# Expert items multiplied in fp32 instead of split f32r, with addresses, weight loads and item groups reordered

## The diff under test

It does four things.

1. The item products are single fp32 matmuls: `item_hT`, `item_aT` and `cT` are fp32 copies made by ScalarE, and the low parts of the items and of `ctx` on VectorE are gone. The MLP products stay split.
2. The addresses of the 11 items (expert column, tile) are computed once into registers on each engine, after the code is loaded, and not at each use. VectorE and ScalarE do this ahead of the first statistics and the copies of `cT`.
3. The weight loads are cut in three: pair 0 first, pairs 1 to 3 after gather 3, pairs 4 to 7 at the end behind the down weights; the scales are cut in two.
4. The order of the item stage is written out. The transposes of the first gate/up weights and the decoding of pair 1 and of the first down weights move into it. `item_in(5)` stays ahead of the first MLP product; `item_out(4)` ends the stage; `transpose_a(5)` and `item_out(5)` go between the products of MLP pair 0.

```diff
-                    mm = products(ps_z[s % 2][:, c * D:(c + 1) * D],
-                                  [(hT_hi[:, kt, rows], hT_lo[:, kt, rows],
-                                    cT_hi[:, kt, cols], cT_lo[:, kt, cols]) for kt in range(KT)])
+                    for kt in range(KT):
+                        mm = nc.tensor.matmul(ps_z[s % 2][:, c * D:(c + 1) * D],
+                                              item_hT[:, s % 2, kt, c * P:(c + 1) * P], cT[:, kt, ds(expert[i], D)],
+                                              start=kt == 0, stop=kt == KT - 1, skip_group_check=True)
...
+                    if n == 0:
+                        pe.wait_ge(a_ready, GROUPS - 1 + m)
+                    if n == 0 and m == 1:
+                        transpose_a(GROUPS - 1)
+                    if n == 1:
+                        pe.wait_ge(a_ok if m else ih_ok, GROUPS)
...
-            pe.wait_ge(cT_lo_ok, 4)
-            for s in range(GROUPS + 2):
-                if s < GROUPS:
-                    item_in(s)
-                if s + 1 < GROUPS:
-                    transpose_item_h(s + 1)
...
+            item_in(0)
+            transpose_item_h(1)
+            transpose_a(0)
+            item_in(1)
+            item_out(0)
+            transpose_item_h(2)
+            transpose_gu(0, 0, 0)
+            transpose_a(1)
...
+            item_in(4)
+            pe.wait_ge(w_lo_ok, 2)
+            transpose_h(0, (ps_h, ps_w), range(0, 2))
+            item_in(5)
+            transpose_a(4)
+            item_out(4)
+            transpose_h(0, (ps_h, ps_w), range(2, 4))
             pe.wait_ge(h_lo_ok, KT)
-            pe.wait_ge(a_ready, GROUPS)
-            pe.wait_ge(a_lo_ok, GROUPS)
             for t in range(NPAIR):
                 gate_up(2 * t)
+                if t == 0:
+                    item_out(GROUPS - 1)
...
-            def lo_item_h(s):
...
-            def lo_item_a(s):
...
-            for half in range(2):
-                for kt in range(KT):
-                    lo_c(half, kt)
+            dve.wait_ge(code_ok, 1)
+            code = dve.value_load(item_code[0:1, 0:1], min_val=0, max_val=E ** ITEMS - 1)
+            tile = tile_of_item(nc.vector, code)
+            plan_masks()
             ln_stats(0)
...
+            load_codes(0, 0, EARLY)
+            load_scales(0, 0, EARLY)
+            sp.wait_ge(s_x[3], 16)
+            load_codes(1, EARLY, NPAIR // 2)
```

More of the change, by code:

```diff
@@ L66, in xattn_ffn @@
         h_sb = sb("h_sb", [P, CT, D], fp32)
-        cT_hi = sb("cT_hi", [P, KT, EF], f32r)
-        cT_lo = sb("cT_lo", [P, KT, EF], f32r)
+        cT = sb("cT", [P, KT, EF], fp32)
+        item_hT = sb("item_hT", [P, 2, KT, 2 * P], fp32)
+        item_aT = sb("item_aT", [P, 2, KT, 2 * P], fp32)
         hT_hi = sb("hT_hi", [P, KT, TOKENS], f32r)
@@ L126, in xattn_ffn @@
         s_ctx = [sem("s_ctx0"), sem("s_ctx1")]
-        s_gusc, s_dsc = sem("s_gusc"), sem("s_dsc")
-        s_gupk, s_dpk = [sem("s_gupk0"), sem("s_gupk1")], sem("s_dpk")
+        s_gusc, s_dsc = [sem("s_gusc0"), sem("s_gusc1")], sem("s_dsc")
+        s_gupk, s_dpk = [sem("s_gupk0"), sem("s_gupk1"), sem("s_gupk2")], sem("s_dpk")
         s_out = [sem(f"s_out{j}") for j in range(TT)]
@@ L143, in xattn_ffn @@
         var_ready, rstd_ready, shift_ready = sem("var_ready"), sem("rstd_ready"), sem("shift_ready")
-        cT_ps, cT_hi_ok, cT_lo_ok = sem("cT_ps"), sem("cT_hi_ok"), sem("cT_lo_ok")
+        cT_ps, cT_ok = sem("cT_ps"), sem("cT_ok")
         item_h = sem("item_h")
-        ih_ps, ih_hi_ok, ih_lo_ok = sem("ih_ps"), sem("ih_hi_ok"), sem("ih_lo_ok")
+        ih_ps, ih_ok = sem("ih_ps"), sem("ih_ok")
         z_ready = sem("z_ready")
@@ L149, in xattn_ffn @@
         a_ready = sem("a_ready")
-        a_ps, a_hi_ok, a_lo_ok = sem("a_ps"), sem("a_hi_ok"), sem("a_lo_ok")
+        a_ps, a_ok = sem("a_ps"), sem("a_ok")
         y_done = sem("y_done")
@@ L224, in _, with load_codes, load_scales @@
                 sp.dma_start(ctx_blocks[:, blocks, :], ctx_v[:, blocks, :]).then_inc(s_ctx[half], 16)
-            def load_codes(part):
-                pairs = slice(part * NPAIR // 2, (part + 1) * NPAIR // 2)
-                cols = slice(part * N // 2, (part + 1) * N // 2)
+            def load_codes(part, first, end):
                 for m, w in enumerate((gate_w, up_w)):
-                    sp.dma_start(gu_pk[:, m, cols].rearrange("p (g c) -> p g c", g=NPAIR // 2),
-                                 w.rearrange("(g p i) c -> p g (i c)", p=P, i=2)[:, pairs, :]
+                    sp.dma_start(gu_pk[:, m, first * 2 * P:end * 2 * P].rearrange("p (g c) -> p g c", c=2 * P),
+                                 w.rearrange("(g p i) c -> p g (i c)", p=P, i=2)[:, first:end, :]
                                  ).then_inc(s_gupk[part], 16)
[L234 to L237, removed]
+            def load_scales(part, first, end):
+                for m, s in enumerate((gate_s, up_s)):
+                    sp.dma_start(gu_sc[:, m, first:end, :].rearrange("p g (i b) -> p g i b", i=2),
+                                 s.rearrange("(g p i) b -> p g i b", p=P, i=2)[:, first:end, :, :]
+                                 ).then_inc(s_gusc[part], 16)
+            load_codes(0, 0, EARLY)
+            load_scales(0, 0, EARLY)
+            sp.wait_ge(s_x[3], 16)
+            load_codes(1, EARLY, NPAIR // 2)
+            for j in range(CT, TT):
+                sp.wait_ge(s_x[j], 16)
             sp.dma_start(d_sc[:, :, :], down_s.rearrange("(h p) b -> p h b", p=P)).then_inc(s_dsc, 16)
-            for j in range(TT):
-                sp.wait_ge(s_x[j], 16)
-            load_codes(1)
             sp.wait_ge(src_ps, 1)
@@ L244, in _ @@
                          down_w.rearrange("(h p) c -> p h c", p=P)).then_inc(s_dpk, 16)
+            load_scales(1, EARLY, NPAIR)
+            load_codes(2, NPAIR // 2, NPAIR)
             for j in range(TT):
@@ L327, in _, with shift_scales, shift_gu_scales @@
             pool.wait_ge(src_ok, 1)
+            def shift_scales(sc):
+                nc.gpsimd.tensor_scalar(sc, sc, FP4_SHIFT, 1.0, ALU.mult, ALU.mult).then_inc(scales_ok, 1)
+            def shift_gu_scales(part, first, end):
+                pool.wait_ge(s_gusc[part], 32)
+                for m in range(2):
+                    shift_scales(gu_sc[:, m, first:end, :].rearrange("p g b -> p (g b)"))
+                pool.wait_ge(scales_ok, 5 if part else 2)
             gather(0)
@@ L338, in _ @@
             gather(7)
+            shift_gu_scales(0, 0, EARLY)
+            dequant_gu(0)
             inv_std(3)
             inv_std(4)
[L341 to L344, removed]
+            inv_std(5)
             pool.wait_ge(s_dsc, 16)
[L346 to L351, removed]
+            shift_scales(d_sc[:, :, :].rearrange("p h b -> p (h b)"))
+            pool.wait_ge(scales_ok, 3)
+            dequant_d(0)
             inv_std(6)
-            dequant_d(0)
+            shift_gu_scales(1, EARLY, NPAIR)
+            dequant_gu(1)
             for t in range(NPAIR):
-                if t < LATE:
+                if 0 < t < LATE:
                     dequant_gu(t + EARLY)
@@ L410, in transpose_item_h @@
                 if s:
-                    pe.wait_ge(ih_lo_ok, s)
+                    pe.wait_ge(ih_ok, s)
                 for kt in range(KT):
@@ L419, in item_in @@
             def item_in(s):
-                pe.wait_ge(ih_lo_ok, s + 1)
+                pe.wait_ge(ih_ok, s + 1)
                 if s >= 2:
@@ L424, in item_in @@
                     c = pos(i)
-                    rows = slice(item_slot(s) + c * P, item_slot(s) + (c + 1) * P)
-                    cols = ds(expert_of(code, i) * D, D)
-                    mm = products(ps_z[s % 2][:, c * D:(c + 1) * D],
-                                  [(hT_hi[:, kt, rows], hT_lo[:, kt, rows],
-                                    cT_hi[:, kt, cols], cT_lo[:, kt, cols]) for kt in range(KT)])
+                    for kt in range(KT):
+                        mm = nc.tensor.matmul(ps_z[s % 2][:, c * D:(c + 1) * D],
+                                              item_hT[:, s % 2, kt, c * P:(c + 1) * P], cT[:, kt, ds(expert[i], D)],
+                                              start=kt == 0, stop=kt == KT - 1, skip_group_check=True)
                 mm.then_inc(z_ready, 1)
@@ L434, in transpose_a @@
                 if s:
-                    pe.wait_ge(a_lo_ok, s)
+                    pe.wait_ge(a_ok, s)
                 for f in range(KT):
@@ L442, in item_out @@
             def item_out(s):
-                pe.wait_ge(a_lo_ok, s + 1)
+                pe.wait_ge(a_ok, s + 1)
                 if s >= 2:
@@ L449, in item_out @@
                     c = pos(i)
[L450 to L454, removed]
+                    for f in range(KT):
+                        mm = nc.tensor.matmul(ps_y[s % 2][:, c * D:(c + 1) * D],
+                                              item_aT[:, s % 2, f, c * P:(c + 1) * P], cT[:, f, ds(expert[i], D)],
```

(205 more changed lines are left out.)

8 lines of the change are left out of this document (removed).

## The program it belongs to

```python
expert = min(clip(token_id, 0, 12499) // 3125, 3)
g = u = layernorm(x) @ ctx[expert].T
x = x + (silu(g) * u) @ ctx[expert].T
h = layernorm(x)                       # no scale or offset
gate, up = h @ dequant(gate_W).T, h @ dequant(up_W).T      # 256 -> 2048
x = x + (gelu_tanh(gate) * up) @ dequant(down_W).T         # 2048 -> 256
# dequant: 4-bit code through a 16-entry table, times one fp32 scale per block of 32
```

## Baseline

| | |
|---|---|
| median of 3 runs | 220.61 us (219.87 to 221.24) |
| the profiled execution | 219.37 us, its span 217.6 us |
| busy: PE, DVE, ACT, POOL | 183.2, 118.0, 79.1, 91.7 us |
| share of the span by engine in the chain that ended last | PE 68%, DVE 18% |
| mean granted TensorE clock | 0.981 |

### One profiled run, no edit

How to read it: one execution, slowest core, us unless ns; L and a number is a source line. 1 busy time by engine, 2 the same in 40 slices (tenths; PEclk the granted TensorE clock), 3 DMA queues, 4 the chain that set the end, 5 groups by cost and what they waited for, 6 DMA issues and landing times.

```text
span 217.6 us, 3227 instructions
## 1 busy us (share of the span) xinstructions
PE 183.2 (84%) x1087; PEld 159.7 (73%) x1087; DVE 118.0 (54%) x257; ACT 79.1 (36%) x138; POOL 91.7 (42%) x113
## 2 busy tenths in 40 slices
PE   4715788654868999999999999999999999999950
PEld 1604677644747888888888988888988888888850
DVE  3666357655589999998988883331211211121150
ACT  2415366162524445454343443422323233232310
POOL 6657120311027665764647463245462233224234
PEclk9999999998899999999999999999999999999995
DMA  5932570000000000000000000000100000000002
GB/s 172 271 68 82 169 245 0 2 3 0 0 2 0 3 0 0 0 3 0 0 0 3 0 0 0 3 0 26 51 24 0 0 0 3 0 0 0 3 26 72
DMA packets 6719, 6.69 MB, mean 31 GB/s; under 512 B 2864, under 2 KB 5936, under 8 KB 6704
## 3 DMA queue, kind: packets, MB, share of 16 engines
q1 hardware_dynamic: 5936, 4.40, 6.7%
q0 software_dynamic: 768, 2.10, 3.3%
HBM read 5.44 MB, written 1.05 MB: 30 GB/s over the span
## 4 chain that ended last, share of the span: by engine, by line
PE 68%; DVE 18%; issue 4%; DMA 2%; DVEq 2%; POOL 2%; ACT 2%; POOLq 1%
PE bank L379 44%; PE bank L502 18%; DVE code_lh L869 3%; DVE x_sb L854 2%; DMA x_sb<-in_x,src 2%; PE bank L474 2%; DVE code_hi L867 2%; DVE wgu_lo L749 2%; POOL out_x L295 1%; DVEq L854 1%; PE bank L485 1%; DVE prod_lo L749 1%; DVE stats L813 1%; DVE prod L952 1%; DVE hT_lo L749 1%
## 5 line engine op out<-in xcount | busy, mean ns | idle before, releaser
L319 POOL TENSOR_TENSOR prod_lo<-prod,prod_hi 128x512 fp32r<-128x512 f32 x31 | 40.4, 1302 | 52.0 <-ACT prod_hi L597 52.0
L379 PE MATMUL bank<-hT_hi,wgu_hi 128*128 128x512 f32 x128 | 51.2, 400 | 1.4 <-DVE wgu_lo L749 1.4
L952 DVE TENSOR_TENSOR prod<-act_sb,bank 128x512 f32<-128x512 f32 x31 | 21.2, 685 | 54.9 <-PE bank L379 54.8
L379 PE MATMUL bank<-hT_hi,wgu_lo 128*128 128x512 f32 x128 | 50.6, 395 | 0.0
L379 PE MATMUL bank<-hT_lo,wgu_hi 128*128 128x512 f32 x128 | 50.5, 394 | 0.0
L657 ACT ACTIVATE act_sb<-bank 128x512 f32<-128x512 f32 x32 | 19.1, 597 | 40.9 <-PE bank L379 40.9
L502 PE MATMUL bank<-wd_hi,prod_hi 128*128 128x256 f32 x128 | 33.0, 291 | 0.0
L502 PE MATMUL bank<-wd_lo,prod_hi 128*128 128x256 f32 x128 | 31.8, 280 | 0.0
L597 ACT ACTIVATE prod_hi<-prod 128x512 fp32r<-128x512 f32 (+1 forms) x33 | 20.3, 618 | 30.2 <-DVE prod L952 28.8
L379 PEld LDWEIGHTS bank<-hT_hi,wgu_hi 128*128 128x128 f32 x128 | 24.1, 188 | 6.1 <-DVE wgu_lo L749 1.8
L379 PEld LDWEIGHTS bank<-hT_hi,wgu_lo 128*128 128x128 f32 x128 | 24.1, 188 | 5.8
(11 more groups left out here) (110 smaller groups left out, 274.2 us busy)
## 6 DMA issues: line engine op xcount, KB each, us to landing
ctx_sb<-in_ctx SPq DMA_DIRECT2D x2, 512.0 KB, 4.4
gu_pk<-in_L_ffn_gate_W_packed SPq DMA_DIRECT2D x2, 512.0 KB, 5.4
gu_pk<-in_L_ffn_up_W_packed SPq DMA_DIRECT2D x2, 512.0 KB, 6.5
d_pk<-in_L_ffn_down_W_packed SPq DMA_DIRECT2D x1, 1024.0 KB, 7.7
x_sb<-in_x,src POOLq DMA_INDIRECT x8, 3.5
out_x<-x_sb,src POOLq DMA_INDIRECT x8, 2.7
gu_sc<-in_L_ffn_gate_scales SPq DMA_DIRECT2D x1, 64.0 KB, 7.2
gu_sc<-in_L_ffn_up_scales SPq DMA_DIRECT2D x1, 64.0 KB, 7.8
```

The source lines that it names most:

```text
L319: nc.gpsimd.tensor_tensor(prod_lo[:, 1 - u, :], prod_sb[1 - u][:, :], prod_hi[:, 1 - u, :].bitcast(fp32), ALU.subtract).then_inc(i_lo_ok, 1)
L379: mm = nc.tensor.matmul(psum, w, m, start=first and n == 0, stop=last and n == 3 * len(terms) - 1, skip_group_check=True)
L952: tt(prod_sb[1 - u][:, :], act_sb[:, u, :], ps_up[u][:, :], ALU.mult).then_inc(inter_ready, 1)
```

## Timing with the edit

Change in run time: -3.3%.

The kernel takes 213.27 us (median of 4 runs, 212.89 to 213.49) where the kernel before, timed beside it, takes 220.69 us: a ratio of 0.9665, 95% interval 0.963 to 0.9699. The profiled execution took 212.89 us, its span is 211.1 us, 6.5 us less than before.

The account below looks back on a forecast made before the run. The prediction took TensorE to bound the kernel, with waits in the item stage to fill: 220.6 us less 11 to 12 us from the stage, start and pair 0 about unchanged, gives about 209 us, range 204.5 to 214.5.

Parts of the forecast that it names:

- TensorE is full from 71 us on and untouched: MLP products from 71 us on: TensorE has no idle time there and the change leaves these products alone.
- A product in fp32 costs four passes of 0.12 us, 0.48 us: Item products: an estimate without a profile row, by which the 44 products cost 21.1 us and not 15.8.
- The stage shrinks from 41.8 to 30.5 us: First item product to first MLP product: products 19.2 us, transposes 6.3 us, stalls and half rate 5 us.
- The start moves by under 1 us either way: Ahead of the first item product at 17.25 us: address arithmetic now under the first gather, but before the first shift.
- Group 5 takes the place of pair 0's old waits: MLP pair 0, 12.0 us: group 5's 2.4 us roughly replace waits of 1.98 and 1.24 us, with decoding earlier.
- The address arithmetic between the residuals goes: Item stage: the change removes this arithmetic from the chain that TensorE waits for; no size of its own given.
- Slower if the fp32 products run at the low clock: Item stage: 44 products at 0.96 us add 26 us to TensorE's 15.8, about 224 us; chance of slower 0.03.

## Review

### Why the prediction was right in direction and a little low in time

**The main cause.** The single fp32 product is what made the kernel faster. Put alone on the kernel before it gives 212.37 us against 218.98 us, a ratio of 0.9688; the whole change has 0.9665 (0.963 to 0.9699). All of the rest without fp32 has 0.9868. Splitting an operand costs a VectorE step of 0.69 us behind ScalarE's copy, and this step has to take its place in VectorE's queue: in the longest wait, 4.63 us, it stood 3.3 us behind residuals, statistics and low parts of weights. TensorE waited for such low parts of items for 14.5 us in all; with fp32 alone it waits 3.3 us for ScalarE's copies. In return a group's four products take 1.74 us, 0.3 us more than twelve split ones spaced 0.12 us. With fp32 alone the item stage, from the first item product to the first MLP product, got 5.9 us shorter. How much of this a split kernel with its low parts placed earlier on VectorE would reach was not run.

**The rest of the change gains and loses about the same amount.** With group 5's transposes, way out and residuals left ahead of the first MLP product, and everything else of the change in place, the kernel took 207.71 us against 218.97 us (0.9452). That is 4.7 us less than fp32 alone. The traces account for 3.5 us of it: against fp32 alone the items start 2.1 us earlier, the stage is 1.9 us longer (TensorE has 147 and 146 matmul records in it, VectorE 3.1 us more work), and pair 0, the first two slices of the MLP, takes 8.7 us and not 12.0 us, without a wait. The move of group 5 behind the first MLP product gives all of this back. A second timing of the same instructions as the kernel after, on the same chip as the 207.71 us, took 212.93 us. Some 2.5 us of this is one wait: the first down product writes the banks of PSUM, where TensorE's products go, that group 5's residuals read, and on VectorE these residuals stand behind a low part and a decoding that are not needed yet. Moved ahead of these, with nothing else altered, the kernel took 209.33 us (0.9564). The wait was gone; pair 0 fell from 14.4 to 12.4 us, and a stretch at the low clock remained in it. Between that kernel and the one with group 5 left in the stage the traces differ by 1.2 us, about the 1.1 us that this stretch cost six gate/up products.

Step by step, as the prediction put it:

- *TensorE is full from 71 us on and untouched.* Right: behind the start of pair 1 the trace before has 146.5 us and the one after 146.6 us.
- *A product in fp32 costs four passes of 0.12 us, 0.48 us.* Close: 0.43 us, two records of 0.217 us. The Trainium skill (TensorE: Matmul & The Clock Gate, section "Wait — 56ns, not 53.3ns?") gives columns over 2.4 GHz plus 2.5 ns from start to start, an estimate of 0.109 us for 256 columns; four of these are 0.437 us, and the trace agrees with its 0.43 us.
- *The stage shrinks from 41.8 to 30.5 us, with 5 us for stalls and the half rate "by guess".* This is the term that was mis-sized: the stage took 35.8 us. TensorE is idle for 6.3 us of it. Half rate comes on top: the first group's way in took 2.07 us and the second's 3.77 us, against 0.87 and 1.74 us at full rate, 3.2 us in these two alone. That is 9.5 us and not 5. (It also counted 42 item transposes where the trace has 38 between these marks, 0.4 us too much.) The last 13 us hold 3.6 us of idle time, since two tiles still go through residual, statistics, GpSimd, normalisation, transposes and both parts of the split before the first MLP product may start.
- *The start moves by under 1 us either way.* Wrong: 3.0 us earlier. By the traces the first statistics, which wait for the first gather, begin 1.75 us earlier (10.40 and not 12.15 us); from them to the first shift it takes 1.54 and not 2.35 us, since the code load and the masks no longer stand between; and from there to the first product 2.3 and not 2.75 us, since the first low part (0.42 us) is gone. With the loads put back alone the statistics began at 11.30 us, so loading less ahead of the gathers gave 0.9 us of the 1.75; why the gather landed the other 0.85 us earlier stays open. With fp32 alone it landed 0.4 us earlier too. The code load and the masks were not run by themselves. Only 1.8 us is left of the lead when the second group's products start, since its normalisation waits for a gather, GpSimd and a decoding.
- *Group 5 takes the place of pair 0's old waits, so pair 0 stays at 12.0 us.* Wrong: 14.4 us. The old waits of 1.98 and 1.24 us did go, as said. But group 5 brought its own 2.2 us, a wait of 2.57 us, and a stretch at the low clock in which twelve down products took 2.69 us and not 1.44 us. The prediction counted the moved work and not what the moved work holds up.
- *The address arithmetic between the residuals goes.* It did not: with the addresses computed at each use in the source the kernel took 212.93 us (0.9704, against 0.9665), and both traces have the same 40 register operations of one kind and 10 each of two others at the residuals. The trace before the change has them too.
- *Slower if the fp32 products run at the low clock.* Only the first ones did: the second group's four took 3.77 us, 0.94 us each. The 224 us named for that case has no working. Its own 26 us more TensorE work, against the 13.3 us that TensorE was idle in the old stage, would make about 234 us, by estimate.

The stage was taken 5.3 us too short and pair 0 2.4 us too short, the start 3.0 us too late. That is 5.3 + 2.4 - 3.0 = 4.7 us, and 209 us with it is 213.7 us, against 213.3 us measured. That the time fell inside the range was partly luck: errors of 7.7 us one way met one of 3.0 us the other way.

### What to carry to other kernels

Where a small product waits for a split made by two other engines, compare the whole hand-over with the passes, not the passes alone: here 0.3 us more on TensorE per group product took away waits that were several times as long, because the step that was dropped also stood in a queue. Look at what stands ahead of such a step before you count it at its own length. When work is moved behind a boundary, look for what its last step releases, here PSUM banks, and give that step its place in the other engine's order too; if that isn't done, the move can cost more than the gap that it fills. And look in the trace whether a computation "done once" in the source is done once by the engine.

### What the runs showed of the hardware

- In the kernel after the first products ran at half rate (eight fp32 records in 3.77 us at 19.71 us, 1.74 us from 28.43 us on), after waits of TensorE of 2.52, 0.77, 1.31 and 0.55 us, while the granted clock of the windows from 10 to 30 us reads 1.00. There the spacing of equal products showed it and the clock's row did not. Later, after the wait of 2.57 us, twelve down products took 2.69 us and not 1.44 us, and there the row does show it (0.73):

```profile
60.00:65.00 5.00, 2.96 (x14) 2.90 (x15) 3.80 (x10) 0.79 (x2) 2.54 (x3) 0.73 0.00 2
```

- The first operation of a down decoding, 128x256 uint16 on VectorE, took 0.28 us while GpSimd was idle for all but its last 0.1 us, and 1.40 us beside a GpSimd subtraction, both in the kernel after:

```profile
38.42 0.28 DVE L898 TENSOR_SCALAR code_hi<-d_pk 128x256 uint16<-128x256 uint16 x1
...
57.06 1.40 DVE L898 TENSOR_SCALAR code_hi<-d_pk 128x256 uint16<-128x256 uint16 x1
```

```profile
57.02 1.29 POOL L327 TENSOR_TENSOR prod_lo<-prod,prod_hi 128x512 fp32r<-128x512 f32 x1 [10.54 <-ACT prod_hi L625]
```

  The Trainium skill (GPSIMD Engine Reference, section "8. Key points") says that GpSimd shares its SBUF interfaces with VectorE and contends with some of its instructions; these rows fit that. This delay was part of what stood ahead of group 5's residuals.
- A group's second residual in `x` begins 0.52 us after the end of the first in nearly every group of every kernel, whether or not the source computes the address at the use (in group 5 of the kernel after it is 0.91 us).
